# Scoring a whole ring of PSUM banks in a run, instead of one key tile in turn

**Profile.** One profiled execution on the slowest core, in us unless ns is written; L12 is line 12 of the kernel. 1 busy time (PEld: TensorE's weight loads), 2 busy tenths in 40 slices (PEclk: granted clock), 3 DMA queues, 4 the chain that ended last, 5 costly groups with the idle time before them and its releaser, 6 DMA issues.

```text
span 1160.3 us, 30825 instructions
## 1 busy us (share of the span) xinstructions
PE 1110.3 (96%) x11469; PEld 570.8 (49%) x11469; DVE 575.4 (50%) x1822; ACT 893.2 (77%) x1369; POOL 131.4 (11%) x215
## 2 busy tenths in 40 slices
PE   9879999977999999999999999999999997999997
PEld 5457766654334444444444444444444443777775
DVE  7999999997131221311312213113122122788886
ACT  4657666757898989989989899899898995556654
POOL 1253566632000000000000000000000000000000
PEclk9899999989899999999999999999999998999999
DMA  5588999960221221312212213122122110000000
GB/s 160 173 277 308 412 404 398 357 267 0 81 89 58 88 80 56 112 56 81 87 56 88 80 56 112 56 81 87 56 86 82 56 56 2 2 14 8 7 14 15
DMA packets 32320, 132.23 MB, mean 114 GB/s; under 512 B 4385, under 2 KB 11533, under 8 KB 32141
## 3 DMA queue, kind: packets, MB, share of 16 engines
q1 hardware_dynamic: 32268, 131.62, 31.8%
HBM read 78.00 MB, written 53.61 MB: 113 GB/s over the span
## 4 chain that ended last, share of the span: by engine, by line
PE 74%; POOL 10%; issue 7%; DVE 6%; ACT 1%; POOLq 0%; DMA 0%; DVEq 0%; SPq 0%; ACTq 0%
PE ps L640 31%; PE ps L654 27%; PE ps L793 5%; PE ps L781 4%; PE ps L786 4%; POOL x_all L1072 4%; POOL arena L1063 3%; POOL x_all L1063 3%; PE ps L636 1%; PE ps L774 1%; PE ps L759 1%; DVE arena L1118 0%; DVE arena L1378 0%; POOLq L1062 0%; DVE arena L1345 0%
## 5 line engine op out<-in xcount | busy, mean ns | idle before, releaser
L982 ACT ACTIVATE arena<-ps 128x400 f32<-128x400 f32 (+4 forms) x864 | 610.3, 761 | 66.3 <-PE ps L640 37.2
L640 PE MATMUL ps<-arena 32*128 32x400 f32 (+1 forms) x3072 | 384.2, 546 | 0.0
L654 PE MATMUL ps<-arena 128*18 128x200 f32 x6144 | 336.4, 336 | 0.2 <-ACT arena L982 0.2
L654 PEld LDWEIGHTS ps<-arena 128*18 128x18 f32 x6144 | 142.3, 97 | 262.4 <-issue 113.7
L1429 DVE COPY arena<-ps 128x400 f32<-128x400 f32 x32 | 18.4, 574 | 379.4 <-PE ps L654 379.4
L640 PEld LDWEIGHTS ps<-arena 32*128 32x128 f32 (+1 forms) x3072 | 126.9, 177 | 130.7 <-ACT arena L982 103.1
L552 PEld LDWEIGHTS ps<-wv_s,arena 128*128 128x128 f32 (+1 forms) x768 | 90.1, 190 | 23.4 <-DMA arena<-ctxT_dram 10.1
L552 PE MATMUL ps<-wv_s,arena 128*128 128x128 f32 (+1 forms) x768 | 98.5, 282 | 2.4 <-DMA arena<-ctxT_dram 1.6
L557 PE MATMUL ps<-arena,wk_s 128*128 128x482 f32 (+1 forms) x192 | 85.1, 578 | 0.0
L1631 DVE SCALAR_TENSOR_TENSOR arena<-ps,arena 100x128 f32<-100x128 f32 x256 | 71.7, 343 | 23.1 <-PE ps L793 21.1
L793 PEld LDWEIGHTS ps<-arena 128*100 128x100 f32 x512 | 62.6, 167 | 17.8 <-issue 9.5
(11 more groups left out here) (173 smaller groups left out, 967.5 us busy)
## 6 DMA issues: line engine op xcount, KB each, us to landing
arena<-v_d SPq DMA_DIRECT2D x30, 864.0 KB, 4.4
arena<-ctxT_dram SPq DMA_DIRECT2D x32, 722.0 KB, 9.5
arena<-k_d SPq DMA_DIRECT2D x30, 722.0 KB, 4.1
v_d<-arena SPq DMA_DIRECT2D x22, 864.0 KB, 10.7
k_d<-arena SPq DMA_DIRECT2D x22, 722.0 KB, 11.6
v_d<-x_all SPq DMA_DIRECT2D x10, 864.0 KB, 12.1
k_d<-x_all SPq DMA_DIRECT2D x10, 722.0 KB, 12.3
arena<-xT_b_dram SPq DMA_DIRECT2D x1, 1600.0 KB, 8.9
```

The costliest lines, as they stand in the source:

```text
L640: return nc.tensor.matmul(ps[0:m, bank, 0:4 * T], kT[u][lo:lo + 32, t * 128:t * 128 + m], qbd[u][lo:lo + 32, :, :], start=True, stop=True)
L654: last = nc.tensor.matmul(ps[32 * j:32 * j + 2 * VW, ACC, un * 200:un * 200 + 200], vst[u][0:m, t, c:c + 2 * VW], pexp[t % 3][0:m, o:o + 200],
L982: nc.scalar.activation(pexp[t % 3][0:m, 4 * T * lo:4 * T * hi].rearrange("p (a n) -> p a n", a=hi - lo), ps[0:m, bank:bank + hi - lo, 0:4 ...
```

**Old kernel.**

- time, median of 3: 1160.68 us (1160.34 to 1162.24)
- the profiled execution's own time: 1162.07 us
- its span: 1160.3 us
- TensorE matmul busy: 1110.3 us (96%)
- ScalarE busy: 893.2 us (77%)
- VectorE busy: 575.4 us (50%)
- mean granted TensorE clock: 0.976

**Computes.**

```
q = (query @ Wq + bq)  # 100 rows per batch row, 16 heads of 8
k = (key @ Wk + bk)    # 1444 rows per batch row
v = (value @ Wv + bv)
scores = einsum('bhqd,bhkd->bhqk', q, k) / sqrt(8)
attn = softmax(scores, axis=-1)
out = einsum('bhqk,bhkd->bhqd', attn, v)
return out @ Wo + bo
```

**Modification.** TensorE's instructions are put in another order; no instruction of any other engine is touched. The ring has 49 entries per batch row (48 scores of a row group and the output projection), that is seven runs of the seven banks. A run is scored whole, and then come the values of the tiles whose last score lay in the run before: in runs 0 to 6 the tiles 10 and 11 (of the batch row before), 0, 1 and 2, 3 and 4, 5 and 6, 7, 8 and 9.

```diff
@@ -123,6 +123,11 @@
 
 OUT_ENTRY = entry(T_OUT, 3) + 1
 OUT_BANK = OUT_ENTRY % BANKS
+RUNS = RING_LEN // BANKS
+GROUP_AT = {entry(t, g): (t, g) for t in range(KT) for g in range(4)}
+VALUES_BEHIND = [[t for t in range(KT) if entry(t, 3) // BANKS == run - 1] for run in range(RUNS)]
+LAST_TILES = [t for t in range(KT) if entry(t, 3) // BANKS == RUNS - 1]
+assert OUT_ENTRY % BANKS == 0
 
 
 def exps_of(t):
@@ -689,21 +694,25 @@
                 if not (isinstance(b, int) and b < KEEP):
                     pe.wait_ge(k_in[u], 8 * (b - u))
                 pe.wait_ge(qbd_ready, b + 1)
-                for t in range(KT):
-                    if first and t == 1:
-                        pe.wait_ge(q_ready, NG)
-                    for g in range(4):
-                        bank_free(b, entry(t, g))
+                for run in range(RUNS):
+                    for e in range(run * BANKS, (run + 1) * BANKS):
+                        if e == OUT_ENTRY:
+                            if not first:
+                                bank_free(b, e)
+                                post_out(b - 1, OUT_BANK)
+                            continue
+                        t, g = GROUP_AT[e]
+                        if first and (t, g) == (1, 0):
+                            pe.wait_ge(q_ready, NG)
+                        bank_free(b, e)
                         if t == KT - 1:
                             passed(pe)
-                        score(u, t, g, entry(t, g) % BANKS).then_inc(scored, 1)
-                    if t >= 2:
-                        pv_tile(b, u, t - 2)
-                    elif not first:
-                        pv_tile(b - 1, 1 - u, KT - 2 + t)
-                    if t == T_OUT and not first:
-                        bank_free(b, OUT_ENTRY)
-                        post_out(b - 1, OUT_BANK)
+                        score(u, t, g, e % BANKS).then_inc(scored, 1)
+                    if run == 0 and not first:
+                        for t in LAST_TILES:
+                            pv_tile(b - 1, 1 - u, t)
+                    for t in VALUES_BEHIND[run]:
+                        pv_tile(b, u, t)
 
             pe.wait_ge(acc_cleared, 2)
             attention(0, 0)
@@ -711,7 +720,7 @@
             with nc.Fori(1, B // 2, engines=[pe.engine], hint_back_edge=True) as i:
                 attention(2 * i, 0)
                 attention(2 * i + 1, 1)
-            for t in (KT - 2, KT - 1):
+            for t in LAST_TILES:
                 pv_tile(B - 1, 1, t)
             pe.wait_ge(kbound_ready, B)
             nc.tensor.matmul(ps[0:H, 0, 0:B], headsel[:], kbound[:, :], start=True, stop=True).then_inc(bound_posted, 1)
```

**Estimate beforehand.** TensorE was taken to set the attention's pace before; after, ScalarE's waits on values and scores sum to 3.6 us idle per batch row against 2.1, 1.5 more, times 32, 50 us slower: 1210 us, range 1180 to 1240.

**Effect.** New time over old: 1.0617, so slower.

| | before | after |
|---|---|---|
| median | 1161.16 us (1160.34 to 1162.24) | 1233.24 us (1231.72 to 1234.48) |
| ratio | | 1.0617, 95% interval 1.0598 to 1.0637 |
| span of the profiled execution | 1160.3 us | 1232.4 us |
| mean granted TensorE clock | 0.976 | 0.977 |

The account below looks back on a forecast made before the run.

Parts of the forecast that it names:

- What makes it slower: Attention: exponentials of tile t wait for values of t-3, now often behind the whole run holding t; 50 us slower, chance 0.84.
- a short wait on scores: ScalarE idles 0.2 to 0.5 us in each run other than 2, 3 and 6, while the first round of scores comes.
- The forecast's loop: Ring of banks: last score 0.88, values tile 0.87, exponentials 0.5, 1.17, mostly another 0.5; 3.3 to 3.8 us per run, before 3.0.
- The saved turns: TensorE in attention: turns fall from 24 to 14 per batch row, a run takes 1.55 us; TensorE alone needs about 20 us.
- The strongest way to the other side, 1128 us: Waits on values fall where ScalarE is busy, saved turns count, half of 66.3 us idle goes; chance of faster 0.12.

Follow-up runs that it names:

- run 0: Not a follow-up kernel: first of the seven runs of seven scores in a batch row of the changed order; ScalarE waits 0.50 us there, measured.

**Why the prediction was right in kind and 23 us short.**

**What makes it slower: right.** The changed order took 1233.24 us against 1161.16. The forecast was that the exponentials of a tile would wait for values that now stand behind a whole run, the seven scores that fill the ring, since only three buffers hold probabilities. That is the main cause. ScalarE's idle time released by values went from nothing that the profile lists to 115.0 us. With six buffers in place of three the changed order took 1188.72 us instead of 1233.24, so 44.5 of the 72 us are this wait; the order of before with six buffers stayed at 1161.36 us, so they are not a gift of more buffers. The wait alone, put into the order of before by setting each tile's values one tile later, cost 305 us, 371.4 us of ScalarE's idle time being released by values.

**Which tiles: three of four.** Counting the seven runs of a batch row from 0, waits were forecast in runs 2, 3 and 6, of 0.95, 0.65 and 0.65 us. They are there, with 1.21, 0.87 and 1.00 us. A fourth was taken for a short wait on scores: in run 0 tile 1 waits 0.50 us for the values of tile 10 of the batch row before.

**The size: the step that fell short.** The forecast summed ScalarE's idle time to 3.6 us per batch row; it came to 4.9 (156.9 over 32). The term that was too small is the waits on values: 3.6 us per batch row (115.0 over 32), where the three forecast ones had 2.25. The waits on scores came to 1.3 us (41.8 over 32), much as forecast. Part of the difference can be told. The forecast took 0.87 us, the length of a values turn's matmul row, as the time until ScalarE goes on, and ScalarE goes on 1.02 us after the turn's start, 0.15 us later in each of the three; the fourth wait adds 0.50. What makes the three longer by the other 0.1 to 0.2 us each is open. The forecast's loop was also added up wrongly: its terms make 3.4 to 3.9 us per run and not 3.3 to 3.8; a run took 3.34 us on average (23.41 over 7).

**Luck in the number.** ScalarE's busy time fell by 0.5 us per batch row, from 19.1 to 18.5, which the forecast had not looked for. Idle and busy time together make 2.3 us per batch row and not the 1.5 forecast, 74 us on the two traces and not 50. By the idle time alone, 2.8 us, the forecast would have been some 40 us short.

**What the forecast did not tell apart: the ring of banks.** It drew one loop, through the values and the banks. The six buffers take the values out of it, and 28.3 us stay. In that kernel two runs per batch row, those behind a single values tile, are held up by 0.75 and 0.74 us until banks are free. That these waits are what is left is shown by halving ScalarE's exponentials (half of the probabilities left out): a batch row of the changed order with six buffers then shrank by 1.49 us, from 22.01 to 20.52, and the kernel took 1139.82 us, the order of before 1143.43. A run that fills all seven banks leaves the reader none to lag behind by; a tile of four banks leaves it three. The Trainium skill, TensorEngine Tiling (Array Packing), section Performance Considerations, says that tiling speeds up TensorE but not the emptying of PSUM, which may become the bottleneck. The traces agree: halving what ScalarE reads and writes gave the changed order with six buffers 49 us (1188.72 to 1139.82), and the order of before 19 us (1162.09 to 1143.43).

**The saved turns: off by most of their worth.** The forecast said that TensorE alone would need about 20 us per batch row in place of 21.1, because 24 turns, each the scores or the values of a tile, become 14. With half the exponentials it needs 20.52 us, and the order of before 20.64 (20.59 and 20.68 by turns): the 21.1 of before held almost half a microsecond of waiting, and the saving is 0.12 us. A saved turn is real: the second tile of a values pair costs 0.68 us (1.48 less 0.80) where a turn of its own costs 0.80, and a second round of scores 0.67 (1.55 less 0.88). But seven scores on four row groups take two rounds, so a batch row has 14 rounds where it had 12, and the run and the pair of values with the last tile, of 36 keys, take 0.27 us more than the others, which the forecast did not count. The Trainium skill, TensorEngine Tiling (Array Packing), section Key Properties, says that a change of tiling mode drains TensorE; the difference between a tile inside a turn and a turn of its own, 0.12 us for values and 0.21 us for scores, agrees with that, though no run here separates a drain from other costs of a turn, and it is small beside a round.

**The strongest way to the other side, 1128 us: did not come.** It needed the waits on values to fall where ScalarE is still busy. They fell where it stood still. Even without those waits, with six buffers, the changed order is 2.4% slower than before, and even with half of the exponentials left out it is 1139.82 us.

**What to carry to other kernels.**

Before the consumers of an engine's results are moved behind a longer run, count for each buffer how far its last reader moves back past the work that needs it again: here the values of t-3 moved behind the scores of t, and three buffers were too few at four places per batch row. A ring that is filled whole in one run has no slack left for its reader; the fewer turns must pay for that wait, and here they were worth 0.12 us of 21 per batch row. Count rounds, not instructions, when they are to run beside each other: on four row groups, four scores took 0.88 us, six 1.54 and seven 1.55.

**What was not expected of the hardware.**

The length of a matmul row in the trace is not the time until its reader goes on. ScalarE goes on 1.02 us after the start of a values turn, in a pair (633.64 to 634.66, and in all four waits of a batch row) as behind a single tile (631.51 to 632.53, in the order of before with the values one tile later), though the single turn's row ends 0.88 us after its start. Where that turn took 1.54 us, at a lower granted clock, ScalarE went on after 1.68 (636.40 to 638.08): again 0.14 us behind the end of the row.

In the same kernel the granted clock was 1.00 (all at 2.4 GHz) from 620 to 636 us, 0.50 (1.2 GHz) from 637 to 639 and 1.00 again from 640, although the matmul rows cover 16.00 of 16.00 us of the stretch ahead of the fall; what set it off was not tried.
